# Query transfers and probability scalings shared between engines image by image, the images in one queue, and new orders of the steps

**Profiler page.** The page is one execution under the profiler, slowest core; times in us unless marked ns, Lnnn a source line. Parts: engine busy times, 40 slices in busy tenths (PEclk is TensorE's granted clock), DMA queues, the critical chain, the costliest instruction groups (busy, mean ns, idle before and its releaser), DMA issues.

```text
span 114.9 us, 3871 instructions
## 1 busy us (share of the span) xinstructions
PE 107.8 (94%) x1519; PEld 83.5 (73%) x1519; DVE 83.0 (72%) x200; ACT 75.6 (66%) x222; POOL 62.9 (55%) x117
## 2 busy tenths in 40 slices
PE   6899999999999979999999999999999899899990
PEld 4479888868886757779676669567666668699980
DVE  0187674666872487668958989989998998998622
ACT  0555497859918989483878598556777587387650
POOL 7952447297871236765303843189988804905800
PEclk9999999999999999999999999999999999999998
DMA  3990000000000000000332000452254332360352
GB/s 22 364 330 0 0 6 3 0 3 0 0 6 0 0 3 6 0 0 5 90 80 60 0 6 23 140 82 38 69 137 51 94 93 79 32 65 0 99 184 94
DMA packets 13473, 6.49 MB, mean 57 GB/s; under 512 B 9360, under 2 KB 12816, under 8 KB 13456
## 3 DMA queue, kind: packets, MB, share of 16 engines
q1 hardware_dynamic: 12336, 4.93, 17.8%
q10 hardware_dynamic: 1120, 1.33, 4.1%
HBM read 4.68 MB, written 1.57 MB: 54 GB/s over the span
## 4 chain that ended last, share of the span: by engine, by line
PE 70%; DVE 8%; POOL 7%; DMA 5%; ACT 4%; issue 2%; ACTq 1%
PE bank L773 9%; PE bank L828 9%; PE bank L865 7%; PE bank L792 6%; DMA x_all<-in_x_dram 5%; PE bank L812 5%; PE bank L879 4%; POOL prob L378 4%; PE bank L855 4%; PE bank L764 3%; PE bank L896 3%; PE bank L757 3%; PE bank L802 3%; PE bank L825 2%; DVE prob L668 2%
## 5 line engine op out<-in xcount | busy, mean ns | idle before, releaser
L378 POOL TENSOR_TENSOR prob<-prob,inv 128x512 f32<-128x512 f32 x16 | 16.8, 1075 | 9.3 <-DVE inv L678 9.2
L478 ACT ACTIVATE prob<-bank,negmax 128x256 f32<-128x256 f32 (+1 forms) x48 | 19.2, 412 | 1.9 <-POOL negmax L357 1.0
L828 PE MATMUL bank<-probT,v 128*128 128x256 f32 x64 | 17.2, 394 | 0.1
L773 PE MATMUL bank<-packed,xT 128*128 128x128 f32 (+1 forms) x96 | 15.0, 280 | 0.6 <-DVE xT L649 0.6
L773 PEld LDWEIGHTS bank<-packed,xT 128*128 128x128 f32 x96 | 13.1, 191 | 3.0 <-issue 2.6
L828 PEld LDWEIGHTS bank<-probT,v 128*128 128x128 f32 x64 | 10.9, 189 | 3.5 <-issue 1.4
L500 ACT ACTIVATE prob<-prob 128x512 f32<-128x512 f32 x16 | 9.8, 630 | 4.1 <-DVE prob L668 4.1
L485 ACT ACTIVATE probT<-bank 128x512 f32<-128x512 f32 x16 | 9.5, 596 | 4.2 <-PE bank L812 3.9
L504 ACT ACTIVATE probT<-bank 128x512 f32<-128x512 f32 x16 | 9.2, 594 | 3.8 <-PE bank L865 3.7
L666 DVE TENSOR_REDUCE negmax<-bank 128x8 f32<-128x512 f32 x16 | 10.9, 683 | 0.9 <-PE bank L855 0.8
L459 ACT ACTIVATE v<-bank 128x256 f32<-128x256 f32 (+1 forms) x24 | 8.9, 387 | 3.9 <-PE bank L773 3.9
(11 more groups left out here) (103 smaller groups left out, 224.0 us busy)
## 6 DMA issues: line engine op xcount, KB each, us to landing
kdiag<-k_rows SPq DMA_DIRECT2D x32, 64.0 KB, 2.2
out_dram<-x_all SPq DMA_DIRECT2D x8, 128.0 KB, 1.9
x_all<-in_x_dram SPq DMA_DIRECT2D x2, 256.0 KB, 4.3
x_all<-in_x_dram ACTq DMA_DIRECT2D x2, 256.0 KB, 5.2
vdiag<-v_rows SPq DMA_DIRECT2D x8, 64.0 KB, 3.0
packed<-in_pack_dram ACTq DMA_DIRECT2D x1, 384.5 KB, 5.7
k_rows<-kT SPq DMA_DIRECT2D x4, 64.0 KB, 1.6
v_rows<-vt SPq DMA_DIRECT2D x4, 64.0 KB, 1.8
```

What stands on the lines that cost most here:

```text
L378: nc.gpsimd.tensor_tensor(p, p, inv[g][:, h, :].unsqueeze(2).broadcast_to([128, HEADS, KEYS]), ALU.mult)\
L478: last = nc.scalar.activation(prob[g][:, t, 0:keys], psum(f"scores{layer}", g)[:, keys * t:keys * t + keys], ACT.Exp, bias=negmax[g][:, t, ...
L773: last = mm(ps[:, wide * t:wide * t + wide], xT[g][:, 128 * t:128 * t + 128], weights, start=True, stop=True)
L828: last = mm(ps[:, 0:TOK], vals[:, k, 0:C], probT[g][:, 0, TOK * k:TOK * k + TOK], start=k == 0, stop=k == TILES - 1)
```

**Old kernel.**

| | before |
|---|---|
| median of three runs | 116.95 us (116.83 to 117.25) |
| the profiled execution, its time and its span | 116.91 us, 114.9 us |
| TensorE (PE) busy | 107.8 us, 94% |
| VectorE (DVE) busy | 83.0 us, 72% |
| ScalarE (ACT) busy | 75.6 us, 66% |
| GpSimd (POOL) busy | 62.9 us, 55% |
| chain of waits by engine | PE 70%, DVE 8%, POOL 7%, DMA 5%, ACT 4% |

**Computes.**

```python
x = _L0_conv_ref(x, ...)   # h = group_norm(x); q, k, v = h@wq+bq, h@wk+bk, h@wv+bv
                           # h + softmax(q k^T / sqrt(128)) v        256 keys per image
x = _L1_conv_ref(x, ...)   # q, k = relu(x@Wq+bq), relu(x@Wk+bk)     16 channels, keys of one row of 16
                           # gamma * softmax(q k^T) v + x
x = _L2_conv_ref(x, ...)   # q, k = x@Wb, x@Wc                       16 channels, 256 keys per image
                           # gamma * softmax(q k^T) (x@Wd) + x
x = _L3_conv_ref(x, ...)   # 8 heads of 16; keys and values from a 3x3 average pool with stride 2
                           # softmax(q k^T / 4) v, then @w_o + b_o + x
```

**Patch.** Layer 0's queries of images 0, 1, 3 and 4 are moved from PSUM by ScalarE and not by VectorE, layer 3's of images 0 and 4 by VectorE and not by ScalarE. The scalings of layer 0 of images 1, 6 and 7 go from GpSimd to VectorE, those of layer 2 of all images but 6 from VectorE to GpSimd. The deviation of each half's mean from the group mean comes straight from matmuls with the averaging matrix less the identity, so VectorE copies and squares it; the variance is summed over two matmuls. All images are loaded in SyncE's queue, and the weights behind them, issued when images 0 and 1 have landed. All five lists are new; `fill` is gone from TensorE's. (The step `halves3` is added as code, but no list has it.)

```diff
 TENSOR_ORDER = """
-warm:15 xT:0@0 warm:1 xT:2@1 mean:0@2 xT:4@3 warm:2 xT:6@1 var:0@3 fuse:0@2 warm:7 mean:2@2 warm:7 v0:0@1 var:2@0
+warm:15 xT:0@0 warm:1 xT:2@1 warm:2 mean:0@2 warm:2 xT:4@3 warm:1 var:0@1 warm:1 xT:6@4 warm:2 fuse:0@3 warm:6 mean:2@3 warm:3 qk0:0@4
+var:2@0 qk0:1@1 v0:0@2 scores0:0@0 scores0:1@2 v0:1@1 qk0:2@3 v0:2@4 qk0:6@5 scores0:2@3 qk0:4@5 scores0:6@0
...
 VECTOR_ORDER = """
-moments:1 moments:0 own:0 mean:0 moments:2 moments:3 moments:5 var:0 moments:4 moments:6 moments:7 shift:0 own:2
-mean:2 var:2 qk0:1 qk0:0 shift:2 max0:1 max0:0 qk0:5 qk0:3 qk0:2 inv0:0 max0:3 inv0:1 qk0:4 max0:5 max0:2 inv0:3 o0:1
+averages:0 clear_keys:0 moments:0 moments:1 own:0 mean:0 moments:2 moments:3 var:0 moments:4 moments:5 moments:6
+moments:7 shift:0 own:2 mean:2 prepare:0 var:2 shift:2 max0:0 max0:1 qk0:2 qk0:6 inv0:0 max0:2 inv0:1 scale0:1 max0:4
...
 POOL_ORDER = """
-clear_values:0 clear_keys:4 clear_keys:5 clear_keys:8 clear_keys:9 clear_keys:10 deviation:0 deviation:2 row:1 row:0
...
-clear_keys:11 spread:6 spread:7 pool:5 pool:4 share3a:0 share3a:1 share3b:1 share3b:0 pool:7 pool:6 share3a:3
-share3a:2 share3b:2 share3b:3 share3a:4 share3a:5 share3b:5 share3b:4 share3a:7 share3b:7 share3a:6 share3b:6
+clear_values:0 clear_keys:8 deviation:0 gate:0 deviation:2 row:0 row:1 scale0:0 row:2 row:4 scale0:2 row:3
+clear_keys:9 scale0:3 clear_keys:4 row:5 spread:0 spread:1 row:6 clear_keys:5 scale0:4 scale0:5 scale2:1 scale2:0
+row:7 spread:2 spread:3 pool:1 pool:0 spread:4 spread:5 clear_keys:10 clear_keys:6 scale2:2 clear_keys:7 scale2:3
+pool:2 clear_keys:11 scale2:4 scale2:5 pool:3 spread:7 spread:6 pool:4 pool:5 share3a:0 share3a:1 share3b:1 scale2:7
+share3b:0 pool:6 pool:7 share3a:3 share3b:3 share3a:2 share3b:2 share3a:4 share3b:4 share3a:5 share3b:5 share3a:6
+share3b:6 share3a:7 share3b:7
...
-            for g in range(0, IMAGES, 4):
+            for g in range(0, IMAGES, 2):
                 sp.dma_start(x_all[:, g:g + 2], x_v[:, g:g + 2]).then_inc(s_x[g], 16)
-            sp.dma_start(packed[W0][:, :], packs[W0][0]).then_inc(s_packed[W0], 16)
+            sp.wait_ge(s_x[0], 16)
+            for n in (W0, W12, CONST_B, W3):
+                sp.dma_start(packed[n][:, :], packs[n][0]).then_inc(s_packed[n], 16)
...
-            def scale_prob0(g):
-
-                pool.wait_ge(s_inv[g], INVERSE0)
+            def scale_prob(layer, g):
+
+                pool.wait_ge(s_inv[g], INVERSE0 if layer == 0 else INVERSE2)
                 p = prob[g][:, :, 0:TOK]
                 nc.gpsimd.tensor_tensor(p, p, inv[g][:, :, 0:1].broadcast_to([128, TILES, TOK]), ALU.mult).then_inc(s_scaled[g], 1)
...
             act.dma_start(packed[CONST_F][:, :], packs[CONST_F][0]).then_inc(s_packed[CONST_F], 16)
-            for g in range(2, IMAGES, 4):
-                act.dma_start(x_all[:, g:g + 2], x_v[:, g:g + 2]).then_inc(s_x[g], 16)
-            act.dma_start(packed[W12][:, :], packs[W12][0]).then_inc(s_packed[W12], 16)
-            act.dma_start(packed[CONST_B][:, :], packs[CONST_B][0]).then_inc(s_packed[CONST_B], 16)
-            act.dma_start(packed[W3][:, :], packs[W3][0]).then_inc(s_packed[W3], 16)
...
-                link(nc.vector.tensor_reduce(out=means[:, at], in_=psum("mean", g)[:, 0:2 * NORM_SIZE[g]].rearrange(
-                    "p (g h) -> p g h", h=2), op=ALU.add, axis=AX.X))
-                link(nc.vector.tensor_tensor(spread[:, at, :], stats[:, at, :, 1],
-                                             means[:, at].unsqueeze(2).broadcast_to([128, NORM_SIZE[g], 2]), ALU.subtract))
-                link(nc.vector.tensor_tensor(spread[:, at, :], spread[:, at, :], spread[:, at, :], ALU.mult))
-                nc.vector.tensor_tensor(spread[:, at, :], spread[:, at, :], stats[:, at, :, 2], ALU.add)\
-                    .then_inc(*drained_by("mean", g))
+                off = view(psum("mean", g)[:, 0:2 * NORM_SIZE[g]], NORM_SIZE[g])
+                link(nc.vector.tensor_copy(spread[:, at, :], off))
+                nc.vector.tensor_tensor(spread[:, at, :], spread[:, at, :], off, ALU.mult).then_inc(s_spread, 1)
...
-            def averages(tile, g, of):
-
-                mm(begin(pe, tile, g)[:, 0:2 * NORM_SIZE[g]], group_avg, of, start=True, stop=True).then_inc(*filled_by(tile, g))
+            def deviations_of_means(g):
+
+                n = NORM_SIZE[g]
+                ps, halves = begin(pe, "mean", g), stats[:, g:g + n, :, 1]
+                off = view(ps[:, 0:2 * n], n)
+                mm(off, avg_less[:, :], halves, start=True, stop=False, skip_group_check=True)
+                for h in range(2):
+                    mm(off[:, :, h], group_avg, halves[:, :, 1 - h], start=False, stop=True, skip_group_check=True)
+                for h in range(2):
+                    last = mm(ps[:, MEAN_AT:MEAN_AT + n], group_avg, halves[:, :, h], start=h == 0, stop=h == 1)
+                last.then_inc(*filled_by("mean", g))
+
+            def variances(g):
+
+                n = NORM_SIZE[g]
+                ps = view(begin(pe, "var", g)[:, 0:2 * n], n)
+                mm(ps, group_avg, stats[:, g:g + n, :, 2], start=True, stop=False)
+                mm(ps, group_avg, spread[:, g:g + n, :], start=False, stop=True).then_inc(*filled_by("var", g))
```

More of the change, by code:

```diff
@@ L27 @@
 DIRECT = 2
+MEAN_AT = 32
 IMAGES_AT_ONCE = 2
@@ new lines @@
+var:2@0 qk0:1@1 v0:0@2 scores0:0@0 scores0:1@2 v0:1@1 qk0:2@3 v0:2@4 qk0:6@5 scores0:2@3 qk0:4@5 scores0:6@0
+scores0:4@5 v0:4@4 probT0:0@2 v0:5@1 probT0:1@4 qk0:3@6 o0:0@2 v0:3@3 scores0:3@6 o0:1@2 qk0:5@3 v1:0@5 qk1:0@2 v1:1@3
+scores0:5@6 probT0:2@5 probT0:3@4 scores1:0@3 scores1:1@2 o0:2@1 v0:6@3 o0:3@4 qk0:7@2 o1:0@1 o1:1@4 v1:3@2 qk1:2@1
+qk2:0@4 scores0:7@2 probT0:4@4 scores2:0@03 probT0:5@4 o0:4@1 v1:2@4 o0:5@6 v0:7@3 scores1:2@0 scores1:3@6 qk1:4@4
+probT2:1@0 v2:1@6 v2:0@3 probT2:0@0 o2:1@6 o1:2@0 o2:0@3 o1:3@0 scores1:5@4 scores1:4@2 qk2:2@0 q3:1@4 v1:5@3 v1:4@0
@@ new lines @@
+scores2:2@26 kv3:0@4 v2:3@3 o1:4@0 o1:5@1 probT0:7@5 v2:2@0 qk2:4@1 probT0:6@5 probT2:2@4 q3:0@1 scores2:4@27 o2:2@5
+o0:7@6 o0:6@5 probT2:3@6 scores3:0@23 scores3:1@75 qk1:6@6 o2:3@2 probT2:4@1 v1:6@7 probT2:5@2 scores1:7@6 scores1:6@0
+v2:5@3 v2:4@6 kv3:2@1 v1:7@0 o2:4@7 o1:6@0 o1:7@3 o2:5@7 qk2:6@3 v2:7@0 q3:3@5 scores2:6@37 q3:2@5 q3:4@0 kv3:4@2
+q3:5@6 v2:6@3 scores3:3@54 probT2:6@7 scores3:2@20 o2:6@1 probT2:7@6 probT3b:1@3 probT3a:1@1 o2:7@6 x3:4@4 probT3b:0@2
+probT3a:0@6 scores3:4@35 kv3:6@0 scores3:5@67 q3:7@3 pv3:1@1 probT3b:3@3 q3:6@1 probT3a:3@2 x3:1@5 x3:3@2 y3:1 x3:5@6
@@ L51 @@
+probT3a:2@3 pv3:0@7 pv3:3@3 scores3:6@51 scores3:7@73 probT3b:2@0 probT3a:4@5 pv3:2@0 y3:3 x3:2@5 x3:0@7 probT3b:4@1
+probT3a:5@0 y3:2 probT3b:5@3 y3:0 pv3:4@1 pv3:5@3 y3:4 x3:6@3 probT3a:6@5 probT3b:6@4 y3:5 x3:7@5 probT3a:7@7
+probT3b:7@6 pv3:6@4 pv3:7@6 y3:6 y3:7
 """
 SCALAR_ORDER = """
-xT:2 xT:4 xT:6 fuse:0 norm:0 norm:1 v0:0 v0:1 norm:5 norm:3 norm:6 norm:4 norm:2 v0:5 exp0:0 exp0:1 norm:7 v0:3
-probT0:0 exp0:3 probT0:1 v0:2 exp0:2 v0:4 qk1:0 probT0:3 exp0:4 exp1:1 exp1:0 probT0:2 v1:0 v1:1 exp0:5 v0:6 probT0:4
@@ L55 @@
[L55 to L59, removed]
@@ L60 @@
-exp3a:7 pv3:2 probT3a:4 pv3:3 probT3a:5 exp3b:7 exp3a:6 probT3b:4 probT3b:5 exp3b:6 pv3:4 pv3:5 probT3a:7 probT3b:7
-probT3a:6 probT3b:6 pv3:7 pv3:6
+xT:2 xT:4 xT:6 fuse:0 norm:0 norm:1 qk0:0 qk0:1 v0:0 norm:2 norm:4 norm:6 v0:1 exp0:0 qk0:4 v0:2 exp0:1 norm:5 v0:4
+norm:3 probT0:0 exp0:2 qk0:3 probT0:1 exp0:4 v0:3 exp0:3 v1:0 norm:7 qk1:0 v1:1 probT0:2 v0:5 probT0:3 exp1:0 exp1:1
+exp0:5 v0:6 exp0:6 v1:3 qk2:0 qk1:2 probT0:4 probT0:5 exp2:1 exp2:0 v0:7 v1:2 exp1:2 exp1:3 probT2:1 v2:1 probT2:0
@@ new lines @@
+v2:0 qk1:4 exp0:7 exp1:5 qk2:2 exp1:4 v1:4 v1:5 q3:1 kv3:0 exp2:2 probT0:7 qk2:4 probT2:2 v2:2 probT0:6 exp2:3 v2:3
+exp2:4 exp2:5 probT2:3 qk1:6 exp3a:1 exp3a:0 probT2:4 exp1:7 exp1:6 v2:4 v1:6 kv3:2 v1:7 probT2:5 v2:5 exp3b:1 exp3b:0
+qk2:6 v2:7 q3:3 exp2:6 kv3:4 q3:2 exp2:7 probT2:6 v2:6 exp3a:3 q3:5 probT2:7 exp3a:2 exp3b:3 probT3b:1 exp3b:2
+probT3a:0 probT3a:1 kv3:6 q3:7 pv3:1 probT3b:0 probT3a:3 exp3b:4 probT3b:3 exp3a:4 q3:6 probT3a:2 exp3a:5 exp3b:5
+pv3:3 pv3:0 probT3b:2 probT3a:4 exp3a:6 exp3a:7 pv3:2 exp3b:6 probT3a:5 probT3b:4 exp3b:7 probT3b:5 pv3:4 pv3:5
@@ L62 @@
+probT3a:6 probT3b:6 probT3a:7 probT3b:7 pv3:6 pv3:7
 """
 VECTOR_ORDER = """
-moments:1 moments:0 own:0 mean:0 moments:2 moments:3 moments:5 var:0 moments:4 moments:6 moments:7 shift:0 own:2
-mean:2 var:2 qk0:1 qk0:0 shift:2 max0:1 max0:0 qk0:5 qk0:3 qk0:2 inv0:0 max0:3 inv0:1 qk0:4 max0:5 max0:2 inv0:3 o0:1
-o0:0 max0:4 clear_keys:0 inv0:2 qk0:6 max1:0 max1:1 inv0:4 turn1:1 max0:6 turn1:0 prepare:0 qk0:7 o0:3 o1:1 o0:2
-inv0:5 o1:0 max0:7 max2:0 max2:1 inv0:6 scale2:0 max1:3 max1:2 o0:4 turn1:3 o0:5 turn1:2 scale2:1 o2:0 inv0:7 o1:3
@@ new lines @@
+moments:7 shift:0 own:2 mean:2 prepare:0 var:2 shift:2 max0:0 max0:1 qk0:2 qk0:6 inv0:0 max0:2 inv0:1 scale0:1 max0:4
```

(98 more changed lines are left out.)

**Estimate beforehand.** The prediction took TensorE, busy 94% of the span, to bound the kernel. From 116.95 us it took 0.6 for the opening and 0.9 for the middle, giving about 115.4 us, range 112.9 to 117.7.

**After the run.** The edit cost 2.5% of the run time.

The changed kernel takes 120.28 us (119.42 to 123.46), against 116.91 us for the kernel before beside it: ratio 1.0248, 95% interval 1.0209 to 1.0287. It is slower by 2.5%. The profiled execution of it was the longest of the four, 123.46 us with a span of 121.7 us, at a mean granted clock of 0.986 where the other three had 0.998 to 1.000, so the 3.4 us at half clock that its profile shows after 100 us cannot be in them.

A forecast was written before the change was run, and what follows sets the result against it.

The forecast's parts named there:

- the opening: Start up to first normalising: variance matmul earlier, fewer VectorE steps, less added matmuls; counted as 0.6 us gained.
- the variance ahead of the last transposes: Opening: the variance matmul of images 0 and 1 runs before the transposes of images 6 and 7, winning 0.6 us.
- two VectorE steps saved: Opening, group norm: four linked VectorE steps, some 0.2 us apart, become two, winning 0.4 us.
- the added matmuls: Opening, group norm: added small matmuls cost about 0.3 us, estimated from the 0.28 of the present one.
- The relief of VectorE: Middle, before layer 3: VectorE freed of 4.2 us, so layer 3 starts earlier; a fifth to a quarter counted, 0.9 us.
- The moved work: Scalings and query transfers of layers 0, 2 and 3 change engines, freeing 4.2 us of VectorE.
- The strongest rival: Pooling and layer 3: GpSimd's four extra scalings, 4.2 us, delay pooling by a third; 118.4 us; chance of slower overall 0.22.

The follow-up runs named there:

- the shift alone: The changed kernel with 48 more TensorE instructions, satisfied waits among the matmuls of layers 0 and 1, nothing else changed; 121.96 us, ratio 1.0360.

**Why the prediction was wrong.**

The prediction was 115.4 us, faster by 1.3%; the change measured 120.28 us, slower by 2.5% (2.9 us at the ratio).

**The main cause: the new arithmetic of the group norm costs 1.6 us.** With the old arithmetic put back and all else of the change kept, the ratio to the kernel before fell from 1.0248 to 1.0108: 1.4 points, which noise may shift by some 0.8 (an estimate from the two intervals). Normalising began at 10.11 us and not at 11.33, of which some 0.4 us is an unequal start of TensorE's full pace in the two profiles. With the whole old opening the ratio was 1.0088, so what queues and order add is less than the noise. In a run with the old opening and 48 idle waits, which reached full pace as late as the changed kernel, the first scores began at 12.83 us against 14.40, so 1.57 us are lost at equal pace.

**The step that failed first: the opening, forecast as a gain of 0.6 us.** The prediction counted 0.6 us won by taking the variance ahead of the last transposes and 0.4 us by two VectorE steps saved, and charged 0.3 us for the added matmuls. The steps did save about 0.4 us (0.36 us for two steps, from 8.03 to 8.39, against 0.76 us for four, from 6.71 to 7.47). The matmuls are the term that was mis-sized: I charged one small matmul, at 0.28 us, where each group of images has five more, five for the means in place of one and two for the variances in place of one. The chain of waits of the changed kernel shows the price of the four that the means add:

```profile
7.04 0.44 PE bank L779 x4
7.48 0.45 PE bank L781 x4
```

Four matmuls (eight records) with two columns each take 0.89 us, 0.22 us apiece, with full weights of 128 x 128 for each. The five of the second group's means stand ahead of the first projection, from 11.16 to 12.44 us, and the second normalising began 1.9 us later than in the kernel before (15.60 against 13.73), pace included. The number of columns that stream said nothing of the price: the transposes of the images, with 128 columns, take 0.44 us for four records too. What the two have alike is the weights of 128 columns that are loaded for each. The Trainium skill, "TensorE: Matmul & The Clock Gate", section "LDWEIGHTS (loading the stationary operand)", gives a load's time by the columns of the weights; for 128 columns that comes to some 107 ns, an estimate by its formula. The trace agrees, with a record every 0.11 us here.

**The variance ahead of the last transposes won nothing.** The prediction saw that VectorE takes the last moments before the factors, and yet counted the gain. With the old arithmetic in the new order the variance's matmul ran at 7.31 us, 0.74 us earlier than in the kernel before (8.05), and normalising still began at 10.11 us against 10.08: GpSimd had the inverse deviations at 8.78 us, and VectorE made the factors only at 9.66, behind its last moments (from 8.99). With the new arithmetic and the transposes put back ahead of the variance, normalising began 0.24 us earlier after first transposes that had begun 0.36 us earlier: no difference.

**The relief of VectorE, forecast as 0.9 us, won nothing.** The moved work was sized about right: VectorE's scalings of layers 0 and 2 fell from 6.4 to 3.4 us and its query transfers from 3.8 to 2.9, 3.9 us where 4.2 was forecast. Its busy time as a whole fell only from 83.0 to 81.0 us, as other steps of it took longer or came in. What failed is the step from VectorE's time to TensorE's: with the old opening put back the first sum of layer 3 began at 72.70 us against 72.39 before, so the relief and the new lists had won nothing by then. Why is not shown; in the kernel before TensorE had been idle for only 0.9 us of the 48 between 24 and 72 us (the second figure of each row is its busy time), so there was little to win.

```profile
24.00:40.00 16.00, 16.00 (x144) 12.16 (x142) 10.02 (x28) 11.74 (x44) 9.35 (x20) 1.00 0.00 2
40.00:56.00 16.00, 15.35 (x168) 12.04 (x168) 12.17 (x34) 11.51 (x46) 9.60 (x18) 1.00 0.02 6
56.00:72.00 16.00, 15.79 (x189) 11.42 (x190) 13.74 (x34) 12.82 (x43) 6.04 (x13) 1.00 0.17 45
```

**A second cost was in no part of the prediction: TensorE's instruction loads, perhaps 0.6 us here.** In the profile of the changed kernel TensorE stops for 1.29 and 1.94 us between matmuls that wait for nothing, 256 instructions apart, until 1.4 us after a 16 KB load of its instructions has ended. Waits that do nothing moved the stops: 48 more instructions took both away, made one of 2.04 us in the last product, and cost 1.1 points (1.0360 against 1.0248, with intervals that overlap); with the old opening the same 48 cost 2.0 points (1.0289 against 1.0088, intervals clear of each other). In five profiles seven such stops came, and all seven stand at the start of a block: counted with its waits, TensorE goes on at its record 1985, 2241 or 3265, which lie multiples of 256 apart. A variant that differs only in having the last transposes ahead of the variance, and whose profile has no stop, ran at 1.0197, 0.5 points or 0.6 us below the changed kernel, with intervals that touch, so this size is an estimate. The kernel before has no such stop: at each block start it arrived at least 0.6 us after it could have gone on, by the same 1.4 us. The new list has the products with the values of images 0 and 3 behind each other, 128 short matmuls in the records, each with its weight load. The list alone does not make the stops: in the variant without them it is the same there, but its two loads began 0.6 and 1.8 us after the block before had been entered, where those of the changed kernel began after 3.3 and 4.6.

**The strongest rival, a GpSimd that delays pooling (118.4 us), named the right side for the wrong reason.** GpSimd did get 3.5 us more busy time at the forecast price of 1.04 us, but with the old opening put back the kernel stands only 0.3 us behind at the first layer 3 sum, and pooling is not what it then waits for: from 72.2 to 81.4 us its chain of waits runs over VectorE and one step of ScalarE, where the kernel before had GpSimd's pooling and scalings on it from 74.2 to 83.2. Nor is GpSimd, 7% of the chain before, among the engines listed for the changed kernel's chain, the smallest of which has 3%.

**What stays open.** Of the 2.9 us, the opening's 1.6 and the 0.6 of the stops leave some 0.7 us, which is no more than their noise; the lists and the moved work may have a part in it, and no run tells. Why the two loads came late (the next three came 0.8 to 1.3 us after the block before had been entered) is argued, not shown: the placement of values and keys was in the DMA queues then, as the timeline of the changed kernel has it:

```profile
93.98 3.56 SPq L319 DMA_DIRECT2D kdiag<-k_rows  x8
```

No run moved those transfers. Nor is it known why TensorE reached its full pace between 3.7 and 4.8 us in three profiles and past 6 in five: its first fifteen matmuls, up to some 4.4 us, were the same in all.

**What to carry to other kernels.**

Count the matmuls that a rewrite adds by their number and their weights, not by their columns: four on tiny operands in a serial opening cost 0.89 us here, where the two VectorE steps that they replaced had cost 0.4. Before counting on the relief of an engine, look at the engine that the chain of waits stays on; here it was nearly full, and the relief won nothing that could be seen. A kernel with a few thousand TensorE instructions, as this one, can also have a price by place: look for "issue" idle time amid a group of matmuls without a wait, and expect that a few instructions more or less can move it.

**What the runs showed of the hardware.**

- TensorE's stream is loaded in blocks of 256 instructions (16,384 bytes). All seven stops without a wait, in five profiles, ended at the start of a block, 1.25 to 1.47 us after the end of the load's packet. At five of them the load had begun late, 3.3 to 4.6 us after the block before had been entered; at the two others it had begun after 1.4 us, and the block of short matmuls was gone through in 1.8 us. A load that began after 3.4 us made no stop where the block took 6.7 us (85.91 to 92.59 us with the shift alone).
- Forty-eight instructions that do nothing made a kernel 2.0 points slower; its profile has a stop of 2.04 us and half clock behind it.
- After stops of 1.66, 1.94, 2.04 and 2.04 us the granted clock fell to half (1.2 GHz): 0.72 as the mean from 100 to 106 us in the changed kernel, 0.65 from 114 us to the end in the shifted one. After stops of 0.68, 1.02 and 1.29 us it stayed at 1.00. Nor did it fall after the wait of 2.00 us for keys in the kernel with 176 instructions more, so the length of a stop alone does not tell.
